# A decoder layer with experts: index buffers doubled, squares and weight splits moved, second results added by the loading transfers

### What is the reference?

```python
# x: (8, 512, 256), ctx: (8, 64, 256), float32; 8 experts, top 2
x = x + attention(layernorm(x))            # 16 heads of 16, qkv and projection
x = x + cross_attention(layernorm(x), ctx, ctx)
h = layernorm(x)
probs = softmax(h @ w_router.T)            # expert_weight, expert_idx = top_k(probs, 2)
flat_out = square(relu(h[tok] @ w1[e].T)) @ w2[e].T * weight   # for both choices
moe_out  = zeros.at[tok].add(flat_out)     # the two choices' results are summed
shared   = square(relu(h @ ws1.T)) @ ws2.T
x = x + shared + moe_out
```

### What was edited?

- rows_i, the indices of the scatters, is held twice, by the parity of the batch, with semaphores for each (rows_out, meta_out).
- meta_rows is filled with its padding by one transfer early, in place of nine late ones.
- The load of the experts' first weights (w1) and its split, and the first half loads of the shared expert, move into batch 7. The split of the second shared weights and those of w2 come after it.
- The squares of the first four half batches go from GpSimd to ScalarE, and the orders of both engines in the stretch between are changed to match.
- The second choices' results are no longer loaded beside the first and added by GpSimd: the transfer that loads them adds them (accum_op), issued by GpSimd.

```diff
-        rows_i = sb("rows_i", [P, 2, TB], I32)
+        rows_i = sb("rows_i", [P, 2, 2, TB], I32)
...
# SyncE, after batch 6
-            batch(7, 1)
+            sp.wait_ge(s_ready, 64 * 7)
+            sp.dma_start(w1[1][:].bitcast(F32), w1_t).then_inc(w1_in, 16)
...
             half_load(0)
             half_load(1)
+            batch(7, 1)
...
             def results_load(b):
 
-                for i in range(2):
-                    first_row = i * B * S + b * S
-                    sp.dma_start(got[:, b, i],
-                                 y_rows[first_row:first_row + S].rearrange("(t p) d -> p t d", p=P)
-                                 ).then_inc(got_in[b], 16)
+                sp.dma_start(got[b // 4][:, b % 4],
+                             y_rows[b * S:b * S + S].rearrange("(t p) d -> p t d", p=P)
+                             ).then_inc(got_in[b // 2], 16)
...
# ScalarE, in a batch
-                    if b == B - 1 and s in (8, 9):
-                        shared_weights_hi(s - 8)
-                    if b == B - 1 and s in (14, 15):
-                        shared_hi(s - 14)
+                    if b == B - 1 and s == 1:
+                        shared_weights_hi(0)
+                    if b == B - 1 and s in (5, 6, 7, 8):
+                        weights_hi(0, s - 5)
+                    if b == B - 1 and s in (11, 12):
+                        shared_hi(s - 11)
...
# VectorE, in send_rows, in a batch, and at the end
-                if not (isinstance(a, int) and a == 0):
-                    dve.wait_ge(rows_out, 16 * 2 * TB * a)
-                    dve.wait_ge(meta_out, 16 * 2 * TB * a)
+                if a >= 2:
+                    dve.wait_ge(rows_out[a % 2], 16 * 2 * TB * (a // 2))
+                    dve.wait_ge(meta_out[a % 2], 16 * 2 * TB * (a // 2))
...
-                    if b == B - 1 and s in (9, 10):
-                        shared_weights_lo(s - 9)
-                    if b == B - 1 and s in (14, 15):
-                        shared_lo(s - 14)
+                    if b == B - 1 and s == 9:
+                        shared_weights_lo(0)
+                    if b == B - 1 and s in (10, 11, 12, 13):
+                        weights_lo(0, s - 10)
+                    if b == B - 1 and s in (12, 13):
+                        shared_lo(s - 12)
...
             def experts_add(n):
-                dve.wait_ge(add1_done, n + 1)
+                b, h = divmod(n, 2)
+                dve.wait_ge(both_in[b // 2], 32)
                 dve.wait_ge(shared_done, n + 1)
...
# GpSimd, after the last batch and after the expert loop
-            shared_square(0)
             row_inverse_std(B - 2, 1)
             row_inverse_std(B - 1, 0)
-            shared_square(1)
-            scatter_rows(B - 2)
+            scatter_rows(B - 2, [0, 1, 2])
             row_inverse_std(B - 1, 1)
-            shared_square(2)
-            shared_square(3)
+            scatter_rows(B - 2, [3])
             scatter_meta(B - 2)
             scatter_rows(B - 1)
             scatter_meta(B - 1)
...
-            for n in range(HALVES):
-                b, h = divmod(n, 2)
-                if h == 0:
-                    pool.wait_ge(got_in[b], 32)
-                pool.tensor_tensor(got[:, b, 0, 2 * h:2 * h + 2, :],
-                                   got[:, b, 0, 2 * h:2 * h + 2, :],
-                                   got[:, b, 1, 2 * h:2 * h + 2, :], ALU.add
-                                   ).then_inc(add1_done, 1)
+            for b in range(B):
+                pool.wait_ge(got_in[b // 2], 32)
+                first_row = B * S + b * S
+                pool.dma_start(got[b // 4][:, b % 4],
+                               y_rows[first_row:first_row + S].rearrange("(t p) d -> p t d", p=P),
+                               accum_op=ALU.add).then_inc(both_in[b // 2], 16)
```

More of the change, by code:

```diff
@@ L73, in decoder_layer @@
     meta_rows = nc.dram_tensor("meta_rows", [SPARE + E * P, 2], F32).ap()
-    y_rows = nc.dram_tensor("y_rows", [RESULTS + 2 * E * P, D], F32).ap()
+    y_rows = nc.dram_tensor("y_rows", [RESULTS + SPARE + E * P, D], F32).ap()
     x_turned = nc.dram_tensor("x_turned", [B, P, KD, S], F32).ap()
@@ L100, in decoder_layer @@
         meta = sb("meta", [P, B * TB, 2, 2])
-        pads = sb("pads", [P, 2 * E, 2])
         next_row = sb("next_row", [P, E])
@@ L163, in decoder_layer @@
             tri_f = sb1("tri_f", [P, 2, P])
-        ws1 = [sb(f"ws1_{i}", [P, KD, FS], F32R) for i in range(2)]
+        got = [None] * 2
+        with ExitStack() as results:
+            got[0] = results.enter_context(nc.sbuf_tensor("got0", [P, B // 2, TB, D], F32))
+        w1 = [sb(f"w1_{i}", [P, E, KD, F], F32R) for i in range(2)]
+        hs = [sb(f"hs{i}", [P, 2, NFS, HB], F32R) for i in range(2)]
+        relu_s = sb("relu_s", [P, 2, 2 * HB])
+        sq_s = sb("sq_s", [P, 2, 2 * HB])
         ws2 = [sb(f"ws2_{i}", [P, NFS, D], F32R) for i in range(2)]
-        hs = [sb(f"hs{i}", [P, 2, NFS, HB], F32R) for i in range(2)]
         with ExitStack() as results:
-            got = results.enter_context(nc.sbuf_tensor("got", [P, B, 2, TB, D], F32))
-        w1 = [sb(f"w1_{i}", [P, E, KD, F], F32R) for i in range(2)]
+            got[1] = results.enter_context(nc.sbuf_tensor("got1", [P, B // 2, TB, D], F32))
         w2 = [sb(f"w2_{i}", [P, E, KD, F], F32R) for i in range(2)]
@@ L176, in decoder_layer @@
         xs2 = [sb(f"xs2_{i}", [P, 2, KD, HB], F32R) for i in range(2)]
-        relu_s = sb("relu_s", [P, 2, 2 * HB])
-        sq_s = sb("sq_s", [P, 2, 2 * HB])
+        ws1 = [sb(f"ws1_{i}", [P, KD, FS], F32R) for i in range(2)]
         xt = sb("xt", [P, RING, D])
@@ L226, in decoder_layer @@
         pos_step = sem("pos_step")
-        rows_done = sem("rows_done"); rows_out = sem("rows_out"); meta_out = sem("meta_out")
+        rows_done = sem("rows_done"); pads_in = sem("pads_in")
+        rows_out = [sem(f"rows_out{i}") for i in range(2)]
+        meta_out = [sem(f"meta_out{i}") for i in range(2)]
         fin_step = sem("fin_step"); zero_done = sem("zero_done"); zero_out = sem("zero_out")
@@ L243, in decoder_layer @@
         mt_in = [sem(f"mt_in{i}") for i in range(META)]
-        got_in = [sem(f"got_in{i}") for i in range(B)]
-        shared_done = sem("shared_done"); add1_done = sem("add1_done"); add2_done = sem("add2_done")
+        got_in = [sem(f"got_in{i}") for i in range(B // 2)]
+        both_in = [sem(f"both_in{i}") for i in range(B // 2)]
+        shared_done = sem("shared_done"); add2_done = sem("add2_done")
         out_done = sem("out_done")
@@ L318, in _ @@
                 (tri_f[:], tri_d), (const[:], const_d),
-                (wp[:], wp_t), (wr[:], wr_t), (meta[:], meta_d), (pads[:], pads_d),
+                (wp[:], wp_t), (wr[:], wr_t), (meta[:], meta_d),
             ):
@@ L394, in first_batch @@
                 scratch_out(2, 0, 3)
+                sp.dma_start(meta_rows.rearrange("(p r) c -> p (r c)", p=P),
+                             pads_d.rearrange("(p r) c -> p (r c)", p=P)).then_inc(pads_in, 16)
             def batch(b, par):
@@ L454, in half_load @@
                              ).then_inc(xs3_in[h], 16)
-            sp.wait_ge(vmm_done, 2 * B)
             for i in range(2):
@@ L460, in _ @@
             half_load(1)
+            batch(7, 1)
             context_load(B - 1)
-            sp.wait_ge(s_ready, 64 * B)
-            sp.dma_start(w1[1][:].bitcast(F32), w1_t).then_inc(w1_in, 16)
+            half_load(2)
+            half_load(3)
             sp.wait_ge(pv_done, SLOTS * B)
             sp.dma_start(w2[1][:].bitcast(F32), w2_t).then_inc(w2_in, 16)
-            half_load(2)
-            half_load(3)
             sp.wait_ge(zeros_set, 1)
@@ L509, in _ @@
             rows = [tile_row(t) for t in range(RING)]
-            sp.wait_ge(zero_out, 16 * 2 * (E + 1))
+            sp.wait_ge(zero_out, 16 * (E + 1))
             sp.wait_ge(turned_out, 16 * B)
             sp.wait_ge(rt_mm, B)
-            sp.wait_ge(rows_out, 16 * 2 * TB * B)
+            for i in range(2):
+                sp.wait_ge(rows_out[i], 16 * TB * B)
             for n in range(RING):
                 tile_load(n, rows[n])
-            sp.wait_ge(meta_out, 16 * 2 * TB * B)
+            for i in range(2):
+                sp.wait_ge(meta_out[i], 16 * TB * B)
             for n in range(RING):
@@ L824, in _ @@
                 used[i % 2] = project_qk(0, i, used[i % 2])
-            pe.wait_ge(w_in, 16 * 9)
+            pe.wait_ge(w_in, 16 * 8)
             for i in range(2):
@@ L876, in shared_down @@
                     mm.then_inc(down_done, 1)
-            pe.wait_ge(ws_lo, 2)
             values(B - 1, 1, SLOTS - 1)
+            pe.wait_ge(ws_lo, 1)
             shared_up(0, 0)
@@ L891, in _ @@
             in_mid = router(B - 2, in_mid)
+            pe.wait_ge(ws_lo, 2)
             shared_down(0, [0])
@@ L896, in _ @@
             in_mid = context_logits(B - 1, in_mid)
+            shared_up(2, 0)
```

(106 more changed lines are left out.)

4 lines of the change are left out of this document (removed).

### What did one profiled run look like?

One profiled execution on the slowest core, in us unless ns is written; L12 is line 12 of the kernel. 1 busy time (PEld: TensorE's weight loads), 2 busy tenths in 40 slices (PEclk: granted clock), 3 DMA queues, 4 the chain that ended last, 5 costly groups with the idle time before them and its releaser, 6 DMA issues. The chain is left out here.

```text
span 957.9 us, 17716 instructions
## 1 busy us (share of the span) xinstructions
PE 856.8 (89%) x5232; PEld 516.9 (54%) x5232; DVE 672.5 (70%) x1551; ACT 588.0 (61%) x1251; POOL 346.1 (36%) x341
## 2 busy tenths in 40 slices
PE   4599999999989999999998999998764899999887
PEld 2223335335434444443533543437764899999887
DVE  4678687788778868878777788735664566665575
ACT  3137676676666677667566666684433677776554
POOL 1104211311153254155136115054566345555640
PEclk9679999999999999999999999998986999999999
DMA  3725931124144133123516411019214454543962
GB/s 118 172 47 127 199 101 55 58 76 92 37 143 66 51 109 95 48 93 105 76 53 170 92 48 35 28 57 272 75 51 83 128 152 139 145 140 117 312 200 88
DMA packets 106242, 101.91 MB, mean 106 GB/s; under 512 B 28966, under 2 KB 99878, under 8 KB 105894
## 3 DMA queue, kind: packets, MB, share of 16 engines
q1 hardware_dynamic: 97574, 82.87, 33.5%
q0 software_dynamic: 8576, 17.90, 5.8%
HBM read 59.41 MB, written 40.98 MB: 105 GB/s over the span
## 5 line engine op out<-in xcount | busy, mean ns | idle before, releaser
L1403 DVE TENSOR_REDUCE mneg<-bank 128x1 f32<-128x512 f32 x512 | 335.5, 682 | 111.1 <-PE bank L617 109.2
L1121 ACT ACTIVATE probs<-bank 128x512 f32<-128x512 f32 x512 | 284.1, 601 | 194.4 <-PE bank L672 192.7
L617 PE MATMUL bank<-KS,QS 96*128 96x512 bf16 x512 | 201.9, 396 | 25.8 <-DVE mneg L1403 15.3
L672 PE MATMUL bank<-QS,KS 98*128 98x512 bf16 x512 | 195.1, 384 | 1.7 <-ACT probs L1121 1.4
L685 PE MATMUL bank<-probs,VO 128*32 128x512 f32 x1024 | 136.4, 604 | 6.7 <-ACT o_sb L1067 6.2
L672 PEld LDWEIGHTS bank<-QS,KS 98*128 98x128 bf16 x512 | 50.5, 99 | 137.0 <-ACT probs L1121 73.5
L617 PEld LDWEIGHTS bank<-KS,QS 96*128 96x128 bf16 x512 | 50.1, 98 | 116.0 <-DVE mneg L1403 79.5
L2026 POOL DMA_INDIRECT y_rows<-yt,mt x72 | 69.0, 959 | 77.6 <-ACT yt L1300 77.3
L1952 POOL DMA_INDIRECT x_rows<-xn,rows_i x64 | 67.1, 1049 | 48.4 <-DVE rows_i L1611 29.9
L849 PE MATMUL bank<-ws,hs 128*128 128x256 f32 x384 | 58.5, 317 | 21.2 <-DVE hs L1714 19.8
L1942 POOL TENSOR_TENSOR rstd<-var,minus_half 128x4 f32<-128x4 f32 x16 | 16.4, 1027 | 153.5 <-DVE var L1466 148.0
(11 more groups left out here) (129 smaller groups left out, 1301.2 us busy)
## 6 DMA issues: line engine op xcount, KB each, us to landing
qk_parts<-parts SPq DMA_DIRECT2D x32, 384.0 KB, 2.5
QS<-qk_parts SPq DMA_DIRECT2D x192, 64.0 KB, 3.1
KS<-qk_parts SPq DMA_DIRECT2D x192, 64.0 KB, 3.2
xt<-x_rows SPq DMA_DIRECT2D x72, 128.0 KB, 2.2
got<-y_rows SPq DMA_DIRECT2D x16, 512.0 KB, 8.7
xs<-in_x SPq DMA_DIRECT2D x8, 512.0 KB, 5.7
x_turned<-xrT SPq DMA_DIRECT2D x8, 512.0 KB, 5.2
xs<-x_turned SPq DMA_DIRECT2D x16, 256.0 KB, 3.7
```

What stands on the lines that cost most here:

```text
L617: pe.matmul(bank[4 + n % 2][:], QS[par][0:KS_ROWS, m, q * P:(q + 1) * P], KS[par][0:KS_ROWS, m, :], start=True, stop=True).then_inc(mx_rea ...
L672: pe.matmul(bank[n % NSB][:], KS[par][0:KM_ROWS, h, kb * P:(kb + 1) * P], QS[par][0:KM_ROWS, h, :], start=True, stop=True).then_inc(s_read ...
L1121: act.activation(probs[:, s % 2, j, :], bank[(GH * s + j) % NSB][:], ACT.Exp, scale=HD ** -0.5).then_inc(exp_done, 1)
L1403: dve.tensor_reduce(mneg[:, g % 2, m % GH * TB + q:m % GH * TB + q + 1], bank[4 + n % 2][:], AX.X, ALU.max, negate=True).then_inc(max_done, 1)
```

### How fast was the old version?

| what | before |
| --- | --- |
| time, median of 3 (lowest, highest) | 962.2 us (961.1, 962.48) |
| the profiled execution: its time, its span | 959.68 us, 957.9 us |
| TensorE, VectorE, ScalarE, GpSimd busy | 856.8, 672.5, 588.0, 346.1 us |
| 700 to 720 us: TensorE, VectorE, ScalarE, GpSimd busy | 9.48, 15.52, 7.00, 11.22 us |
| 720 to 740 us: the same | 9.30, 8.05, 6.27, 15.02 us |
| 800 to 820 us: the same | 20.00, 12.61, 15.07, 9.82 us |
| 900 to 920 us: the same | 15.97, 14.84, 10.29, 18.58 us |
| data moved at 800 to 820, 900 to 920 us | 146, 333 GB/s |

### Did it help?

Run time went down by 1.6%.

| what | before | after |
| --- | --- | --- |
| time, median (lowest, highest) | 962.2 us (961.1, 962.48) | 947.67 us (944.41, 948.35) |
| ratio, 95% interval | | 0.9844 (0.982 to 0.9868) |
| span of the profiled execution | 957.9 us | 942.6 us |
| last attention values start on TensorE | 646.19 us | 646.77 us |
| last expert indices (rows_i) made | 710.63 us | 698.69 us |

The kernel is 1.6% faster. The last three rows say where: the expert loop starts 19.3 us earlier, the end begins 16.5 us earlier, and the end itself lasts 71.0 us instead of 69.7. So all of the gain lies ahead of the loop, some 3 us of it were lost as the loop started, and the new end costs 1.2 us.

The account below looks back on a forecast made before the run. The prediction took two handovers as the bound: last rows reaching DRAM before the expert loop, and shared inputs queued behind result loads at the end. 962.2 - 9 + 1 - 5 = 949 us, between 941 and 957.

Parts of the forecast that it names:

- 9 us from an earlier expert loop: Before the expert loop: earlier last scatters, perhaps without their stall, and a shorter TensorE wait start the loop 9 us earlier.
- 1 us back for batch 7: In batch 7: about 3 us more work each on ScalarE and VectorE costs 1 us, TensorE being the fullest engine.
- 5 us from the end: At the end: eight loads leave the hardware queue and GpSimd's additions vanish, gaining 5 us, not all 7.8 of TensorE's wait.
- squares and a landing lie on the path of the last scatters: Before batch 7's scatters: a 4.53 us landing and some 6 us of GpSimd work leave; scatters start 4 to 6 us earlier.
- the scatters may also run without their stall: At batch 7's scatters, before the expert loop: they may lose a stall of several us seen in the old profile.
- the second index buffer shares in this: Before batch 7's scatters: with two index buffers VectorE needn't wait for batch 6's 4.53 us landing before overwriting indices.
- the early split of the weights costs 1 us in batch 7 and helps after it: Half the weights' split moves into batch 7: 1 us lost there, and TensorE's other wait before the loop shrinks.
- TensorE's other wait before the loop: Before its first tile TensorE waits 9.76 us for VectorE's shared hidden parts; claimed to shrink, no separate size given.
- The way to slower that the forecast named: At the end: slow adding transfers hold VectorE ahead of hidden parts TensorE needs; 20 us later, 969 us; chance of slower 0.10.
- VectorE gets faster without GpSimd's additions: At the end: 25.4 us of GpSimd additions running beside VectorE vanish; no separate size given for VectorE.

### Why was the prediction right in its time and wrong in two of its terms?

The forecast was 949 us; 947.7 was measured. It had 9 us from an earlier expert loop, 1 us back for batch 7, and 5 us from the end. In the traces the loop ended 16.5 us earlier, the last attention values came 0.6 us later (part of the 16.5), and the end lost 1.2 us. Two errors nearly cancelled, so that the time came out within 1.3 us is in part luck.

The main cause of the gain is that GpSimd no longer squares for the shared expert while it scatters rows. With the squares of the first four half batches put back on GpSimd, in their old order among the scatters, and all else kept, the kernel took 0.995 of the time before (0.9933 to 0.9968) instead of 0.9844: 10.2 of the 15.0 us came back. That order also makes rstd, the inverse deviation for batch 7's last norm, two scatters (2.5 us) later, and no run parts this from the squares.

**That squares and a landing lie on the path of the last scatters, and leave it: right in kind, but mis-sized.** The forecast took the time at which batch 7's indices are computed, near 707 us, as fixed, and so put the last scatters only 4 to 6 us earlier. They came 12 us earlier, as the indices themselves were made at 698.7 us. The squares had cost more than GpSimd's own 9 us of work for the eight instructions. The third half batch's stood behind eight row scatters, and ScalarE waited 8.3 us for it in order. Not all of that counts: the last norm of batch 7 needed rstd from GpSimd too, which stood behind the same scatters until 688.5 us, and the norm began at 691.6. But TensorE, also in order, waited for the hidden part made from the square, and its product, 5.5 us long, stood ahead of the turning of that norm. So the last router came at 699.7 us where it now comes at 688.1. The 8.3 us stood in the list of ScalarE's waits of the kernel before, and the forecast didn't ask who had to wait for the squares, only where they lay in GpSimd's own order.

**That the scatters may also run without their stall: in part right, and the cause is open.** From the first of the last scatters to the first tile it took 25.9 us before and 18.5 after, 7.4 of the 19.3 us by which the first tile came earlier. The longest scatter still took 2.58 us, where it had taken 4.19. The gain stayed when the squares went back to GpSimd (18.2 us), so they aren't its cause. It goes with the padding of meta_rows, which the kernel before writes in eight small transfers beside these scatters: 25.9 and 25.3 us in the two profiled kernels that do so, 18.2 to 20.7 in the six that write it early. No run changes the padding alone.

**That the second index buffer shares in this: small, and not clear of noise.** With the waits of one buffer put back the kernel stood 2.7 us above the kernel after (ratio 0.9872, 0.983 to 0.9914, against 0.982 to 0.9868), and its last indices came 2.0 us later. Once the squares are gone the scatters of batch 6 land at 700.4 us, and there is little left to wait for. What the buffer would bring with the squares in place wasn't measured.

**That the early split of the weights costs 1 us in batch 7 and helps after it: neither is shown.** The last attention values came 0.6 us later, but in the six profiled kernels that have the rest of the change ahead of the loop they came anywhere from 646.8 to 649.7 us, and at 647.9 in the one of them without the early split. With the split put back after the attention the kernel was 1.2 us slower, within the noise. TensorE's other wait before the loop, for VectorE's hidden parts, shrank only from 9.76 to 8.59 us.

**Missed: that the fifth tile holds up the loop.** The first tile was turned 19.3 us earlier, but the loop ended only 16.5 us earlier. SyncE asks for the first four tiles, then waits for the meta rows to land (726.0 us), and only then asks for the fifth, so TensorE stood 5.11 us with a loop just begun.

**That the end gains 5 us: wrong.** The forecast said that eight loads leave the hardware queue, that the additions vanish, and that the adding transfers move the same bytes. They move the same bytes, but at twice the packet time. While the transfer engines were full, the kernel after moved 237 GB/s and the old end 350; the adding queue took 6.2 us of all engines for a MB, plain loads 3.1. The shared inputs, issued among them, took 17.3 and 9.1 us to land, and TensorE's end got no shorter. The kernel before with only its end replaced took 1.0016 of its time (0.9996 to 1.0036), and the changed kernel with the old end 0.9819 (0.978 to 0.9857), where a gain of 5 us from the new end would have put it near 0.99. With the adding transfers left out, so that the second choices' results are missing from the output, the end lasted 60.3 us instead of 71.0. With them loaded plainly and added on GpSimd it lasted 68.2 us in the changed kernel and 69.7 in the kernel before. So most of the 10.6 us is the price of the second results in either form, and the adding form costs 1.2 to 2.8 us of TensorE's end, by single traces, in place of a gain.

**The way to slower that the forecast named did occur, without its size.** VectorE waited in order for the added results, 6.6 us, ahead of a hidden part whose ScalarE part was ready at 889.2 us, and TensorE stalled 2.9 us for it. That wasn't on the chain that set the end, because the next shared inputs landed only at 902.3 us, so it cost nothing beside them, and not 20 us.

**That VectorE gets faster without GpSimd's additions: right, and worth nothing.** A hidden part took 0.688 us instead of 0.911. In the Trainium skill, "SBUF — State Buffer", section "Who interferes with whom", a VectorE instruction with two SBUF inputs contends with a GpSimd instruction that reads SBUF; the two numbers agree with that, for these are subtractions of two SBUF tensors, and VectorE's sums of the same size with one input in a bank of PSUM took 0.682 us before and 0.684 after. But VectorE waited 31.8 us for ScalarE in that stretch, 25.7 before, so its speed was not what the end hung on.

### What carries over to other kernels?

When a slow or busy engine does a small piece of work for another engine, its price can be more than its duration, as whoever needs the result waits in order, and then those behind them: look in the list of waits for that engine's name before summing its instructions. Then look at what else the waiting engine needed from the same place; here part of the 8.3 us would have been waited for anyway. When an input time of your sum (here the ready time of the indices) is read from the old trace, ask whether the change moves it too. When a change has many parts, put back the small ones too, each by itself: here 7.4 us of the earlier first tile have only a suspect. And before additions are handed to transfers, look at whether the transfer engines are full there: if they are, the additions are paid in bandwidth that something else on the critical path needs.

### What did the runs show of the hardware?

- Adding transfers (float32, 512 KB each, DRAM to SBUF, issued by GpSimd) held the total at 236 to 238 GB/s over 28 us in all five profiled kernels that had them, where plain loads held 349 and 350 in the two with sixteen of them. In packet time that is 6.2 against 3.1 us of all sixteen engines for a MB. The plain loads beside the adding ones took 3.7 us for a MB. Whether the adding or GpSimd's queue costs this, no run shows.
- A stall of TensorE can cost more than itself: after one of 2.9 us the granted clock fell from 1.00 (full, 2.4 GHz) to a mean of 0.62 over the next 4.3 us, most of them at the lower level, and the next 24 products took 4.61 us instead of 3.04 (behind one of 1.33 us they took 3.11); the mean granted clock was 0.88 in 882 to 910 us with adding transfers, and 1.00 over 866 to 930 us without them.
- Beside GpSimd's additions a VectorE subtraction of 128 x 512 float32 from SBUF took 0.907 and 0.911 us in two kernels, without them 0.687 to 0.688 us in six.
- The same instructions up to the loop's end finished 3.4 us apart in two profiled runs (866.95 and 870.30 us), much of it in the landing of the last meta rows (3.71 and 4.48 us) and what followed it. In the kernel with the squares back on GpSimd the last attention values, ahead of any square, came 3.0 us later than in the kernel after. Differences of that size between single traces say nothing here.
